# A graph recommender's list kernel: a hop's set carried and summed in two halves, and the first 40 columns of the last list packed during the third pass

## The diff under test

A set is carried by two calls of `carry_pair` (two columns each, at units 5 and 7 of a half body) where `carry` did four columns at unit 3, and summed by two calls of `sum_pair` at units 0 and 1 of the half body behind, where `sum_cols` stood at unit 4; ScalarE's reading of the sums moves from units 3 and 11 to 5 and 13, and the last set of the pass is carried and summed behind its body. In the last body and the tail of the third pass VectorE packs up to 40 edges for each partition out of the first 512 words, in twelve pieces between units, and clears their bits in `word`. They form a list of five rounds that all engines work through ahead of the two others. The leftover columns of the second hop stand behind two steps of `close_up` instead of all ten.

```diff
+    EARLY, EARLY_ROUNDS = LAST + 2, 5
+    EARLY_COLUMNS = EARLY_ROUNDS * 2 * SET
+    EARLY_STEPS = (RUN - 1).bit_length()
...
                         broadcast(level, chunk)
+                        if level == LAST and chunk == BUFFERS:
+                            for to, of in ((early_bits, bits_dram), (early_packed, packed_dram), (early_values, vals)):
+                                sp.dma_start(to, of[:, 0:RUN]).then_inc(s_early, 16)
...
-                    with pool.Fori(1, MAIN) as r:
+                if level in (LAST, EARLY):
+                    with pool.Fori(1, MAIN if level == LAST else EARLY_ROUNDS) as r:
                         for t in range(SLOTS):
                             last_gather(t)
                             last_landed((t - LAG) % SLOTS)
-                take(pool, s_rounds["pool"], 1)
-                more = pool.value_load(rounds_i[0:1, level, 2:3], min_val=1, max_val=most_rounds[level] - 1)
-                with pool.Fori(0, more) as r:
-                    for t in range(SLOTS):
-                        last_gather(t)
-                        last_landed((t - LAG) % SLOTS)
+                if level != EARLY:
+                    take(pool, s_rounds["pool"], 1)
+                    more = pool.value_load(rounds_i[0:1, level, 2:3], min_val=1, max_val=most_rounds[level] - 1)
+                    with pool.Fori(0, more) as r:
+                        for t in range(SLOTS):
+                            last_gather(t)
+                            last_landed((t - LAG) % SLOTS)
                 for t in range(SLOTS - LAG, SLOTS):
                     last_landed(t)
...
                 take(pool, s_pass["pool"], 1)
                 add_beyond(LAST - 1)
-                for level in (LAST, LAST + 1):
+                for level in (EARLY, LAST, LAST + 1):
...
-                if i == 3 and earlier_pair:
+                level, pair, earlier_pair, this_pair, next_pair = hop
+                if i == 5 and earlier_pair:
                     take_sums(1)
-                    stage(level, pair * (2 * SET) + SET, 1)
-                if i == 11:
+                    if this_pair:
+                        stage(level, pair * (2 * SET) + SET, 1)
+                if i == 13 and this_pair:
                     take_sums(0)
                     if next_pair:
...
-                    merged = range(first, min(first + MERGED, n))
+            def sum_pair(h, first, n=SET):
+
+                merged = range(first, min(first + MERGED, n))
+                if first == 0:
+                    take(pe, s_sel[h], 1)
+                    take(pe, s_source_here[h], 1)
+                for j in merged:
                     for of in merged:
                         pe.matmul(sums_bank[:, j * GROUP:(j + 1) * GROUP], sel[:, of, (j - first) * P:(j - first + 1) * P], carried[:, h, of, :], start=(of == first), stop=(of == merged[-1]))
                     last = pe.matmul(out_bank[0:GROUP, 0:DIM], carried[:, h, j, :], source[:, h, j, :], start=False, stop=False, skip_group_check=True)
-                last.then_inc(s_summed[h], 1)
+                if merged[-1] == n - 1:
+                    last.then_inc(s_summed[h], 1)
 
             def beyond(level):
 
                 columns = pe.value_load(rounds_i[0:1, level, 1:2], min_val=1, max_val=W - IN_PASS[level])
...
-                    if carries and i % 8 == 1:
+                    if i % 8 < 2 and (carries if i >= 8 else sums_before):
+                        sum_pair(1 - i // 8, i % 8 * MERGED)
+                    if carries and i % 8 == 3:
                         spread_cols(i // 8)
-                    if carries and i % 8 == 4:
-                        sum_cols(i // 8)
-                if carries and n < BODY:
-                    sum_cols(1)
+                if sums_behind:
+                    for first in range(0, SET, MERGED):
+                        sum_pair(1, first)
...
 
-                if level == LAST:
-                    with pe.Fori(0, MAIN - 1) as k:
+                if level in (LAST, EARLY):
+                    with pe.Fori(0, MAIN - 1 if level == LAST else EARLY_ROUNDS) as k:
                         for t in range(SLOTS):
                             last_sum(t)
+                if level == EARLY:
+                    return
                 first = MAIN - 1 if level == LAST else 0
...
-                    alone = PAIRS[0] if level == 1 else 0
+                    alone = (0, PAIRS[0] + 1, 1)[level]
                     for k in range(alone):
-                        read_body(level, BODY, True, carries=True)
+                        read_body(level, BODY, True, carries=(k < PAIRS[level - 1]), sums_before=(k > 0))
                     with pe.Fori(alone, BODIES) as k:
-                        read_body(level, BODY, True, carries=(level == LAST))
-                    read_body(level, TAIL * UNITS, False, carries=(level == LAST))
+                        read_body(level, BODY, True, carries=(level == LAST), sums_before=(level == LAST))
+                    read_body(level, TAIL * UNITS, False, carries=(level == LAST), sums_before=(level == LAST), sums_behind=(level == LAST))
...
+            def early_hits():
+
+                here = slice(0, RUN)
+                take(dve, s_early, 16 * 3)
+                settle(dve.tensor_tensor(early_bits, word[:, here], early_bits, ALU.bitwise_and))
+                settle(dve.tensor_scalar(early_hit, early_bits, 0.0, 0.0, ALU.is_gt, ALU.add, accum_out=early_left[:, :]))
+                dve.tensor_scalar(early_distance[0], early_hit, 0.0, None, ALU.is_equal)
+                settle(dve.tensor_tensor_scan(early_scan, ones_f[:, 0:1].to_broadcast([P, RUN]), early_hit, 0.0, ALU.mult, ALU.add))
+                settle(dve.tensor_scalar(early_bits, early_scan, float(EARLY_COLUMNS), -1.0, ALU.is_gt, ALU.mult))
+                settle(dve.tensor_tensor(word[:, here], word[:, here], early_bits, ALU.bitwise_and))
+
+            def early_distances():
+
+                settle(dve.tensor_tensor_scan(early_scan, ones_f[:, 0:1].to_broadcast([P, RUN]), early_distance[0], 0.0, ALU.mult, ALU.add))
+                settle(dve.tensor_tensor(early_distance[0], early_scan, early_hit, ALU.mult))
+
+            def early_close_up(step):
+
+                by = 1 << step
+                n = min(RUN, EARLY_COLUMNS + (1 << EARLY_STEPS) - by)
+                old, new = early_distance[step % 2], early_distance[(step + 1) % 2]
+                to, of = slice(0, n - by), slice(by, n)
+                settle(dve.tensor_scalar(early_moves[:, 0:n], old[:, 0:n], by, None, ALU.bitwise_and))
+                dve.tensor_scalar(early_stays[:, 0:n], early_moves[:, 0:n], 0.0, None, ALU.is_equal)
+                settle(dve.copy_predicated(early_packed[:, to], early_moves[:, of], early_packed[:, of]))
+                dve.tensor_tensor(new[:, 0:n], old[:, 0:n], early_stays[:, 0:n], ALU.mult)
+                settle(dve.copy_predicated(early_values[:, to], early_moves[:, of], early_values[:, of]))
+                settle(dve.copy_predicated(new[:, to], early_moves[:, of], old[:, of]))
...
+            def early_piece(i):
+
+                if i == 0:
+                    early_hits()
+                elif i == 1:
+                    early_distances()
+                elif i < 2 + EARLY_STEPS:
+                    early_close_up(i - 2)
+                elif i == 2 + EARLY_STEPS:
+                    early_unpack()
+
+            def read_body(level, n, before=None, more=True, carries=False, early=()):
 
                 for i in range(n):
-                    if carries and i % 8 == 3:
-                        carry(level - 1, i // 8)
+                    if carries and i % 8 in (5, 7):
+                        carry_pair(level - 1, i // 8, i % 8 - 5)
                     coming = (i + AHEAD) % BODY
                     if coming in VECTOR_UNITS and (more or i + AHEAD < n):
                         spread_low(coming)
                     mask_words(level, i, before)
+                    if i in early:
+                        early_piece(early[i])
+                if carries and n < BODY:
+                    for first in range(0, SET, MERGED):
+                        carry_pair(level - 1, 1, first)
...
+            def carry_pair(level, h, first, n=SET):
+
+                merged = range(first, min(first + MERGED, n))
+                spot = slice(first, merged[-1] + 1)
+                of_pair = slice(first * P, (merged[-1] + 1) * P)
+                if first == 0:
+                    take(dve, s_cols, 1)
+                    dve.tensor_tensor(to_trash[:, h, 0:n], trash_of[:, 0:n], c4[:, h, 0:n], ALU.subtract)
+                for j in merged:
                     until = (j - first + 1) * P
                     last = dve.scalar_tensor_tensor(sel[:, j, 0:until], cols_bank[:, first * P:first * P + until], c4[:, h, j:j + 1], before_set[:, MERGED * P - until:],
```

(128 more changed lines are left out.)

3 lines of the change are left out of this document (removed).

## What the kernel has to compute

```python
all_emb = concatenate([user_emb, item_emb])        # 12500 + 25000 nodes, 64 wide
acc = e = all_emb
for _ in range(3):                                 # 375000 edges
    e = segment_sum(vals[:, None] * e[cols], rows, num_segments=37500)
    acc = acc + e
light_out = acc / 4
user_lm = 0.1 * (phi3 @ phi4 @ user_lm_T) + 0.9 * (phi2 @ user_lm_T)
gamma_id = sum(light_out[:12500][users] * light_out[12500:][items], axis=1)
gamma_lm = sum(user_lm[users] * item_lm[items], axis=1)
return 0.5 * gamma_id + gamma_lm
```

## Baseline

| what | us |
|---|---|
| time, median of 3 runs | 1977.87 (1975.73 to 1996.77) |
| profiled execution, its own time | 1988.14 |
| its span, slowest core | 1986.4 |
| spans of the 8 cores | 1806.7 to 1986.4 |
| busy in it: PE, DVE, ACT, POOL | 591.3, 896.6, 578.2, 949.5 |
| 304 gathers of embeddings and 304 of weights, last list (L558, L560) | 307.8 and 309.5 busy |
| first gather of the last list | 1082.4 |

### Profiler output for the unedited kernel

One profiled execution on the slowest core, in us unless ns is written; L12 is line 12 of the kernel. 1 busy time (PEld: TensorE's weight loads), 2 busy tenths in 40 slices (PEclk: granted clock), 3 DMA queues, 4 the chain that ended last, 5 costly groups with the idle time before them and its releaser, 6 DMA issues. The chain is left out here.

```text
span 1986.4 us, 21757 instructions; the slowest of 8 cores (1806.7 to 1986.4 us)
## 1 busy us (share of the span) xinstructions
PE 591.3 (30%) x6706; PEld 247.2 (12%) x6706; DVE 896.6 (45%) x1402; ACT 578.2 (29%) x797; POOL 949.5 (48%) x901
## 2 busy tenths in 40 slices
PE   0246651466631156766610111011111111111111
PEld 0201110122100012222210000000000001000000
DVE  5548897367988446666687105972000000000000
ACT  3147760356840045555400111011111111111111
POOL 1000005143016436665621667886666666676664
PEclk9987785567875567676755555555555555555555
DMA  7399950978920286675320110001111111111111
GB/s 218 134 252 274 291 140 1 238 183 210 280 69 1 42 185 142 136 142 131 77 69 6 24 24 17 16 21 23 23 25 24 20 24 22 24 24 21 24 24 16
DMA packets 68643, 179.98 MB, mean 91 GB/s; under 512 B 32381, under 2 KB 32381, under 8 KB 58093
## 3 DMA queue, kind: packets, MB, share of 16 engines
q1 hardware_dynamic: 33149, 149.54, 28.5%
q0 software_dynamic: 35296, 28.24, 8.7%
q10 hardware_dynamic: 144, 1.57, 0.2%
HBM read 149.08 MB, written 30.18 MB: 90 GB/s over the span
## 5 line engine op out<-in xcount | busy, mean ns | idle before, releaser
L718 ACT ACTIVATE work<-lists,step_bias 128x2048 f16<-128x2048 uint8 x207 | 400.6, 1992 | 221.3 <-ACTq L399 167.7
L1120 DVE SCALAR_TENSOR_TENSOR lists<-lists,digits,map_bank 128x1024 f32<-128x1024 uint8 x276 | 345.6, 1278 | 155.1 <-DVEq L399 148.4
L558 POOL DMA_INDIRECT work<-emb,last_idx x304 | 307.8, 1012 | 181.3 <-POOLq L399 92.5
L560 POOL DMA_INDIRECT work<-weights,last_idx x304 | 309.5, 1018 | 92.6 <-issue 78.9
L873 PE MATMUL bank<-work 128*64 128x64 f32 x608 | 101.2, 318 | 795.8 <-issue 554.0
L686 ACT ACTIVATE work<-work,last_cvr 128x64 f32<-128x64 f32 x304 | 89.1, 340 | 742.7 <-ACTq L399 400.6
L835 PE MATMUL map_bank<-work,step_map 64*32 64x512 f16 x3312 | 174.4, 500 | 250.1 <-PEq L399 179.9
L513 POOL DMA_INDIRECT weights<-work,dst x66 | 118.8, 1800 | 266.1 <-POOLq L399 220.9
L1438 DVE TENSOR_TENSOR light<-light,bank 64x256 f32<-64x256 f32 x1 | 0.4, 411 | 543.8 <-DVEq L399 543.8
L548 POOL DMA_INDIRECT found<-edge_records,at_i x72 | 79.0, 1097 | 337.0 <-POOLq L399 317.8
L873 PEld LDWEIGHTS bank<-work 128*64 128x64 f32 x608 | 77.1, 214 | 820.1 <-issue 820.0
(11 more groups left out here) (254 smaller groups left out, 772.4 us busy)
## 6 DMA issues: line engine op xcount, KB each, us to landing
lists<-row_low_digits SPq DMA_DIRECT2D x138, 512.0 KB
lists<-row_words SPq DMA_DIRECT2D x276, 128.0 KB
weights<-zeros SPq DMA_DIRECT2D x36, 512.0 KB, 12.4
work<-emb,last_idx POOLq DMA_INDIRECT x304
work<-weights,last_idx POOLq DMA_INDIRECT x304
edge_records<-lists SPq DMA_DIRECT2D x1, 4608.0 KB, 20.3
lists<-row_bits SPq DMA_DIRECT2D x3, 1536.0 KB, 11.5
lists<-vals SPq DMA_DIRECT2D x2, 1536.0 KB, 18.4
```

Of the source, the lines that this page charges most:

```text
L558: pool.indirect_dma_start(last_source[:, t, j, :], None, emb, bass.IndirectOffsetOnAxis(last_col(t, j), 0)).then_inc(s_last_got[t], 16)
L560: pool.indirect_dma_start(last_weight[:, t, j, :], None, weights[1], bass.IndirectOffsetOnAxis(last_row(t, j), 0)).then_inc(s_last_got[t], 16)
L718: act.activation(steps[:, b, :, :].rearrange("p r c -> p (r c)"), low[:, h, u * RUNS * RUN:(u + 1) * RUNS * RUN], ACT.Sign, bias=step_bias ...
L1120: dve.scalar_tensor_tensor(masked[level][:, i % 4, :], word_of[level][:, h, u * HALF_SETS * RUN:(u + 1) * HALF_SETS * RUN], digits[:, 0:1] ...
```

## On the chip

Slower: a run takes 3.6% more time than it did.

The changed kernel takes 2055.65 us (median of 4 runs, 2049.98 to 2061.24) against 1981.32 us of the kernel before, measured beside it: a ratio of 1.036, 95% interval 1.029 to 1.043. It is slower by some 74 us. Some executions of every kernel here show a lower granted clock on the four cores of one die and take a few per cent longer; the ratios leave them out, the medians and ranges do not. The profiled execution took 2049.98 us with a span of 2047.9 us on core 0.

A forecast was written before the change was run, and what follows sets the result against it. No engine was taken as full in the third pass; behind it GpSimd's gathers and what lets each list start set the end. 1978 + 39 - 13 = 2004 us; predicted 2002, range 1950 to 2025.

The forecast's parts named there:

- 39 us lost in the lists: Behind the third pass: GpSimd runs out of the first list and starts the second at 1418 instead of 1379.0, costing 39 us.
- 13 gained in the passes: Third pass and second's start: shorter half bodies, less the early VectorE operations that find no idle time; net gain about 13 us.
- the gain put down for the split: Half body of about 24 us shortened by 2 to 3: some 25 us over the third pass, 5 to 10 over the second's start.
- the wait for the second list: VectorE waits for 80 columns instead of 40 before packing, its turn coming at 1292; GpSimd runs out long before 1418.
- The early pieces: Last body and tail of the third pass: some 40 us of small VectorE operations, of which half finds idle time.
- The earlier start: Second hop's last leftover set done at about 1029.6 instead of 1073.3, some 44 us earlier; gathers from about 1039, not 1082.
- The way in which the kernel might have become faster: Third pass near VectorE's 65% busy share: its 300 us fall by 75 or more, kernel about 1940 us; faster by over 1%: 0.17.

## Review

### Why the prediction was right in its direction and wrong in its size

The forecast was 2002 us, slower by 24, in a range up to 2025 (its own sum gives 2004); the kernel took 2055.65. It had two terms, 39 us lost in the lists and 13 gained in the passes. On core 0, the slowest, the passes lost 69.5 us and the lists gained 8. Both terms had the wrong sign there, so that the direction came out right was luck. The step that failed, and that made the loss, is the gain put down for the split; the other one is the wait for the second list, built on a list start that the trace does not have.

**The main cause of the loss: ScalarE reads a hop's sums too close behind TensorE.** The change splits the carrying and the summing of a set in two and moves them to later units. The forecast took that for a gain of 2 to 3 us in each half body, as it looked at the pieces of VectorE and TensorE and not at the distance from the writing of the sums to their reading. Before, TensorE wrote a set's sums at unit 4 and ScalarE read them 7 units behind, at unit 11; the change writes them at units 8 and 9 and reads them at 13. ScalarE works in program order, and TensorE takes the steps that ScalarE makes two units ahead. So ScalarE stops at unit 5 or 13 with hardly any steps handed on, waits 8.6 to 9.8 us for the sums, copies and stages for 2.3 us, and makes the next steps only then; at one such place TensorE waits 3.7 us for them, VectorE 6.0 us for TensorE. Six sets took 177.0 us instead of 152.1, so a half body lost 4.2 us.

- With the split alone, without the early list, the kernel took 2152.67 us against 2115.27 of the kernel before on that chip, and every core lost 46 to 58 us.
- With the split alone but the reads at units 7 and 15, the kernel took 1985.50 us against 1998.43 of the kernel before on the first chip (ratio 0.989, 0.982 to 0.996), at 24.3 us a set. The split without the close read is thus a gain of some 13 us on core 0, where 30 to 35 had been forecast, or nothing: on the other chip the whole change with the later reads was no faster on core 0 than the early list alone. Two unit numbers decide between that and the loss.
- The kernel before, with nothing changed but the reads moved from units 3 and 11 to 0 and 8, lost 42 to 46 us on each of cores 0 to 3 and more on the others (2197.29 against 2115.27 on the slowest). So the loss needs neither the smaller pieces nor the early list.
- The whole change with the later reads took 2122.20 us against 2115.27, 7 us more, and 25 us more on core 0; the early list alone cost 23 there. The whole change as it is lost 73 on the first chip.

The lower clock of TensorE (0.55 of full speed in these sets, 0.68 before) comes with the close read: it was back at 0.69 with the split and the later reads, and it was 0.63 in the kernel before with the earlier reads, against 0.71 on the same core with the early list alone, which has the old reads. It is no small part of the loss: of the 25 us that six sets grew by, TensorE's busy time makes up 16 (116.5 instead of 100.3), for the same matmuls. How much the waits would have cost at the old clock was not measured.

**The early pieces.** The packing of the early list was forecast as 40 us of small operations on VectorE, half of them in idle time. The four sets with pieces in them took 144.5 us, 26 more than four at 29.5, where 20 were forecast. VectorE's busy time in them was 29 us more than in four sets ahead of them (96.4 against 67.4), so most of it was paid and little found idle time. This term was low by 6 us.

**The earlier start.** The leftover columns of the second hop were to come some 44 us earlier, behind two close-up steps instead of ten. That held: from VectorE's last word copy of the pass to the first gather it was 83.0 us and is 43.1. The 40 us that this saves were there; but as the pass ended 69.5 us later, the first gather came 29.6 us later instead of 43 earlier.

**The wait for the second list.** The forecast said that VectorE's turn to pack the second list, for which TensorE must first have transposed the first list's counts, would come behind 80 columns instead of 40, and that GpSimd would have run dry before the second list was ready. The first half is right: VectorE's turn came at 1360.9, 249 us behind the first gather, where it was 128 before, and VectorE waited 154.1 us for it. The second is wrong for core 0. A gap of 6.1 us ahead of the gather at 1379.0 had been taken for the start of the second list. The trace of the kernel before has that start 52 us later, in ScalarE staging two groups in a row, and with TensorE's second transpose of the counts (timeline):

```profile
1429.78 0.21 ACT L678 ACTIVATE last_cvr<-lists 128x12 f32<-128x12 f32 x1 [0.27 <-ACTq L399]
...
1430.23 0.20 ACT L678 ACTIVATE last_cvr<-lists 128x12 f32<-128x12 f32 x1
...
1430.37 0.37 PE L884 MATMUL bank<-ident,near 128*1 128x128 f32 x1
...
1431.23 0.94 POOL L558 DMA_INDIRECT work<-emb,last_idx  x1 [3.91 <-issue]
```

So the first list had 112 columns, of which 98 lay ahead of that gap, and GpSimd had gathers for 99 us left when VectorE had packed the second, not for 45. After, VectorE begins to unpack at 1477.3 and GpSimd is through the first list at 1486.2: the room is used up, but nobody waits. GpSimd's wait at 1490.33 is 4.15 us, about the 3.91 that it was before.

On other cores the forecast wait did come. GpSimd waited 49.5 us ahead of the second list on core 1, 39.5 on core 3, 31.3 on core 4 and 10.7 on core 2, where none of these cores had waited over 7.1 us between two gathers before. Core 1 of the changed kernel (timeline: VectorE begins to unpack, ScalarE stages, GpSimd gathers):

```profile
1516.24 0.15 DVE L1391 COPY left<-near_half 128x1 f32<-128x1 f32 x1 [0.77 <-DVEq L417]
...
1521.62 0.21 ACT L700 ACTIVATE last_cvr<-lists 128x12 f32<-128x12 f32 x1 [45.83 <-ACTq L417]
...
1523.08 0.94 POOL L579 DMA_INDIRECT work<-emb,last_idx  x1 [49.52 <-POOLq L417]
```

These cores had been 45 us and more shorter than core 0, so the wait hardly shows in the time; but in one of the four runs core 3 was the slowest.

**What the lists did lose** on core 0 was not in the forecast. The early list and the first list have 120 columns together and had 112, while the second has 192 in both (windows of the embedding gathers on core 0, before and after):

```profile
1082.00:1431.00 349.00, 126.63 (x112) 0.50 0.10 21
1431.00:1972.00 541.00, 181.14 (x192) 0.50 0.11 23
```

```profile
1112.00:1490.00 378.00, 138.45 (x120) 0.50 0.09 21
1490.00:2040.00 550.00, 181.30 (x192) 0.50 0.11 23
```

The one round more, at some 2.8 us a column, is 22 of the 29 us. Six of the other cores gather 8 or 16 columns more as well, and one the same number. Why the count grows was not tried; the likely reason is that partitions with fewer than 40 edges in their first 512 words leave early slots empty, and that the evening between partitions works only from column 48 of what is left.

**The sum**, for core 0 of the profiled executions: end of the third pass +69.5 (26 of it the early pieces, 4 from ahead of that pass, the other 39 the sets), pass end to first gather -39.8, early and first list +29.5, the rest +2.4: 61.6, against spans of 1986.4 and 2047.9. The way in which the kernel might have become faster, a third pass that runs near VectorE's busy share, did not come: even with the split alone and the later reads the pass was 24.3 us a set, with VectorE busy 69% of it.

### What to carry to other kernels

When a piece of work between two in-order engines is moved, keep the distance in units between its writing and its reading, counted against how far the reader must be ahead with its other product; here 4 units instead of 6 turned a gain of 1% at best into a loss of 46 to 58 us a core. Before a wait is priced, find the list or stage boundary by what only a boundary does (two staged groups in a row), not by a gap in the stream, and look at every core: the wait that core 0 did not have was 49.5 us on core 1. Work that is given a list of its own is paid in the rounding of that list: count the rounds before and after.

### What the runs showed of the hardware

The gathers that GpSimd issues slow down while VectorE closes up the list: 0.94 us each with VectorE idle, 1.1 to 2.3 us beside it (timeline of the changed kernel, GpSimd):

```profile
1382.28 1.24 POOL L581 DMA_INDIRECT work<-weights,last_idx  x1 [0.30 <-issue]
1383.82 2.08 POOL L579 DMA_INDIRECT work<-emb,last_idx  x1 [0.30 <-issue]
```

30 columns took 116 us in that stretch, 3.9 us each, against 2.8 elsewhere. On core 0 it stretched GpSimd's first list to just beyond the time at which VectorE had the second one ready. The Trainium skill, in "SBUF — State Buffer", section "Who interferes with whom", says that VectorE in a 2-port mode and GpSimd take turns at one pair of ports, and that the one who comes second is blocked fully for the instruction; the trace agrees in so far as the gathers went from 0.94 to as much as 2.3 us, but no run here took VectorE's operations apart, so which of them do it is not shown.

The same code has a different pace on different chips and cores: with the old units a set took 23.9 us on core 0 of one chip and 25.3 us on core 0 of another, and with the reads three units earlier 27.3 us on core 0 and 35.9 us on core 7 of the same chip. The same earlier reads cost core 0 42 us and core 7 95.
